# The order of the loads and of the modulation at the beginning, and the gated MLP of layer 1 without VectorE

## The chip, the core and the metric

The kernel runs on one core of a Trainium2 chip. It is one program with five instruction streams: TensorE (PE, matrix products and transposes), VectorE (DVE), ScalarE (ACT), GpSimd (POOL) and SyncE (SP, which only starts DMAs here). The streams meet at semaphores; each engine works through its own list in order. The metric is the device time of one execution in microseconds, from the first to the last instruction and what lies around them.

## The reference, cut to what matters

Four layers work on x of shape (4, 512, 256) in float32. Layer 1 (index 0 in the code), which the change touches:

```python
m = silu(cond) @ w_ada + b_ada            # nine vectors of 256: shift, scale, gate for three parts
h = ln(x) * (1 + sc_msa) + sh_msa
x = x + window_self_attention(h) * g_msa  # windows of 128, 16 heads of 16
h = ln(x) * (1 + sc_mca) + sh_mca
x = x + topk_cross_attention(h, ctx) * g_mca   # 64 context rows, the 16 largest scores, then softmax
h = ln(x) * (1 + sc_mlp) + sh_mlp
u = h @ w_m1 + b_m1                       # 2048 columns
a, b = u[..., :1024], u[..., 1024:]
x = x + (silu(a) * b @ w_m2 + b_m2) * g_mlp
```

Layers 2 and 3 are of the same make with full self-attention (512 keys), softmax cross-attention over 64 rows, a gelu MLP with 1024 hidden columns and two gates. Their modulation is silu(cond) @ W_mod with six vectors. Layer 4 has a router, three experts and an output gate. Layers 1 to 3 each need their modulation vectors (`mod`), and layer 1's head needs W_mod of layers 2 and 3 only much later.

## The kernel before, in words

A phase i (0 to 11) is one batch element in one of the first three layers: i = 4 L + b. For each phase there is a "prepare" (norm, transposes, q and k in four chunks `qk(i, c)`, split into two parts by ScalarE and VectorE, put to DRAM scratch by SyncE), a core (the score tiles `tile`, their maxima on VectorE, the maxima back into the q stacks through `mT`, `m_ev` and `mget`, then `keys`, `exp`, `weigh`, `heads`) and two lanes h = 0, 1 of 256 rows each: out_s, residual, norm, query, cross-attention scores, top-k steps, pT, heads_x, out_x, residual, norm, the MLP units `up`, and `down`. Phase i + 1's preparation runs beside phase i.

The order of the instructions on each engine is not written by hand. `make_plan` (L208) adds each stage with an estimated time, the stages that it waits for, and a lane; `Plan.orders` (L120) walks through time as a list scheduler: it takes the stage that can begin first, and among those that begin within SLACK (0.2 us) of it on the same engine, the one with the longest way to the end, less what `behind` and the table HOLD (L187) add. HOLD has one number for an engine, a stage and a layer. BEHIND (L203) is a number for the top-k stages. Stages with a ScalarE table (`exp`, `up0`) are held back while a block of another table is open: once the first MLP unit of a lane (i, h) is placed, nothing with the exp table is placed until the last unit of that block.

The MLP of layer 1 has eight units for each lane, so 4 batches x 2 lanes x 8 = 64 in all. Unit u (`up`, L1272) computes two blocks of 128 hidden columns, u and u + 8, into the two halves of one PSUM bank. ScalarE's `gelu` (L1621) reads the first half, adds its bias and applies silu, and writes `hid`. VectorE's `mulb` (L1965) reads the second half, adds its bias and multiplies into `hid`:

```python
V.scalar_tensor_tensor(out=hid[:, h, u, :], in0=bank[:, R + h, HT:2 * HT], scalar=vecs[:, mv_:mv_ + 1],
                       in1=hid[:, h, u, :], op0=ALU.add, op1=ALU.mult).then_inc(hid_ok[h].sem, 1)
```

The next unit of the lane uses the same bank and waits for `hid_ok`; `down` (L1287) waits for the eighth.

The beginning, before: SyncE and ScalarE each issue half of the bias vectors and of w_ada. SyncE goes on with the context, all of x and W_mod of layer 2 (`ada_w[1]`); ScalarE goes on with the 17 loads of layer 1's early weights (`load_layer(ac, 0)`, L1523) and its two MLP weights (`load_late(ac, 0)`), and only then copies the transposed vectors out of PSUM, applies silu to cond and evicts the contexts (L1525 to L1535). TensorE transposes the vectors and the contexts (L1026 to L1036), then runs `ada(0)`, the modulation's 18 blocks of columns; `mod`, `gate_T`, `gate_ev` and `gate_put` bring the gates through TensorE and ScalarE to DRAM. `ada(1)` and `ada(2)` (12 blocks each) are one stage each and stand where the plan puts them: `ada(1)` ahead of `qk(0, 0)` and `ada(2)` ahead of the third chunk. `out_s` of phase 0 waits for all three gates.

GpSimd computes the norms' rstd, copies v, builds k_bd, multiplies biases by gates (`bg`, L974), and adds the biases to x (`addb`, L984).

## Time and profile before

| | us |
|---|---|
| median of 3 runs | 2037.27 (2034.44 to 2039.8) |
| the profiled execution's own time | 2031.13 |
| its span | 2029.3 |
| TensorE busy | 1813.0 (89%) |
| VectorE busy | 1263.9 (62%) |
| ScalarE busy | 773.9 (38%) |
| GpSimd busy | 242.4 (12%) |

The profile's page also has the busy share of each engine in 40 slices of 50.7 us:

```profile
PE   5777778878869899999999999999999998999998
...
DVE  2359787878888777668585785767767323131332
ACT  1133333333424435345364453644535322222321
POOL 1120011111011021020210202012021100000000
PEclk9688979979989999999999999999999969999999
DMA  8664105005003015113220231421310100100000
```

A digit is a tenth of the slice, PEclk the granted TensorE clock in tenths of full speed (2.4 GHz). Layer 1 ends near slice 15, layer 2 near 23, layer 3 near 34, layer 4 fills the rest.

### The profile page before, as it was taken

How to read it: one execution, taken by the hardware profiler on the slowest of the kernel's cores; microseconds unless marked ns; L12 is line 12 of the kernel's file. 1: busy time of each engine (PE TensorE's matmuls, PEld its weight loads, DVE VectorE, ACT ScalarE, POOL GpSimd, SP SyncE). 2: the span in 40 equal slices, each digit the busy share in tenths (PEclk: the TensorE clock that was granted, in tenths of full speed). 3: DMA queues.
4: the chain of work that ended last, by engine and by line, in shares of the span. 5: the costliest groups of instructions: out<-in, count | busy, mean ns of one | idle time of the engine just before them, and what ended most of it. 6: DMA issues, size and time to landing. Idle time of an engine off the chain costs nothing. (4 is left out here: it accounts for less than half of the span.)

```text
span 2029.3 us, 25681 instructions
## 1 busy us (share of the span) xinstructions
PE 1813.0 (89%) x9263; PEld 1113.7 (55%) x9263; DVE 1263.9 (62%) x3356; ACT 773.9 (38%) x1210; POOL 242.4 (12%) x379
## 2 busy tenths in 40 slices
PE   5777778878869899999999999999999998999998
PEld 5454645645545464544645446454564766567565
DVE  2359787878888777668585785767767323131332
ACT  1133333333424435345364453644535322222321
POOL 1120011111011021020210202012021100000000
PEclk9688979979989999999999999999999969999999
DMA  8664105005003015113220231421310100100000
GB/s 281 158 146 113 33 3 124 11 12 123 2 5 100 18 50 143 33 45 98 65 56 17 71 77 53 128 63 49 78 24 4 39 1 26 47 11 0 11 11 11
DMA packets 68972, 118.68 MB, mean 58 GB/s; under 512 B 8551, under 2 KB 28131, under 8 KB 68335
## 3 DMA queue, kind: packets, MB, share of 16 engines
q1 hardware_dynamic: 51533, 93.02, 18.2%
q10 hardware_dynamic: 17314, 24.02, 3.8%
q8 instruction: 74, 1.21, 0.3%
q14 instruction: 51, 0.42, 0.1%
HBM read 74.00 MB, written 39.87 MB: 56 GB/s over the span
## 5 line engine op out<-in xcount | busy, mean ns | idle before, releaser
L1592 ACT ACTIVATE probs<-bank 128x1024 f32<-128x1024 f32 x288 | 294.6, 1023 | 335.7 <-PE bank L1188 291.8
L1875 DVE TENSOR_REDUCE nm<-bank 128x2 f32<-128x1024 f32 x256 | 311.6, 1217 | 139.3 <-PE bank L1162 138.6
L1283 PE MATMUL bank<-hR_all,weights 128*128 128x256 f32 x1024 | 260.9, 402 | 29.8 <-DVE hid L1968 24.2
L1283 PEld LDWEIGHTS bank<-hR_all,weights 128*128 128x128 f32 x1024 | 193.6, 197 | 82.4 <-DVE hid L1968 37.3
L1047 PE MATMUL bank<-weights,hid 128*128 128x256 f32 x832 | 197.1, 392 | 6.2 <-DVE hid L1968 3.3
L1047 PEld LDWEIGHTS bank<-weights,hid 128*128 128x128 f32 x832 | 158.4, 195 | 39.2 <-issue 11.8
L1627 ACT ACTIVATE hid<-bank,vecs 128x256 f32<-128x256 f32 x192 | 83.9, 471 | 231.6 <-PE bank L1283 231.5
L1206 PE MATMUL bank<-probs,v_aug 128*32 128x512 f32 x1024 | 140.8, 623 | 9.8 <-ACT probs L1592 9.1
L1162 PE MATMUL bank<-k_stack,q_stack 56*128 56x512 f32 x512 | 125.2, 485 | 15.5 <-DVE nm L1875 15.0
L1188 PE MATMUL bank<-q_stack,k_stack 64*128 64x512 f32 x512 | 124.8, 484 | 9.4 <-ACT probs L1592 6.7
L1188 PEld LDWEIGHTS bank<-q_stack,k_stack 64*128 64x128 f32 x512 | 48.8, 187 | 134.8 <-issue 104.7
L1238 PE MATMUL bank<-k_bd,qT_all 128*128 128x512 f32 x192 | 112.9, 673 | 4.5 <-ACT hid L1618 3.8
L1909 DVE TENSOR_TENSOR bank<-bank,gate_rows 128x512 f32<-128x512 f32 x56 | 39.0, 696 | 117.2 <-issue 60.7
L2065 DVE SCALAR_TENSOR_TENSOR xn<-bank,pr,xn 128x256 f32<-128x256 f32 x48 | 23.2, 484 | 133.6 <-PE bank L1442 132.8
L1099 PE MATMUL bank<-hT,weights 128*128 128x512 f32 x192 | 103.8, 667 | 2.7 <-DVE split L1840 2.0
L1162 PEld LDWEIGHTS bank<-k_stack,q_stack 56*128 56x128 f32 x512 | 48.6, 186 | 100.9 <-DVE nm L1875 53.0
L937 POOL TENSOR_SCALAR var_eps_r<-mv_r 128x2 f32<-128x2 f32 x48 | 10.7, 224 | 771.3 <-DVE mv_r L1813 770.7
L1962 DVE RECIPROCAL p_tm_all<-bank 128x256 f32<-128x256 f32 x48 | 84.0, 1751 | 17.0 <-PE bank L1264 16.7
L1618 ACT COPY hid<-bank 128x512 f32<-128x512 f32 x96 | 55.6, 583 | 98.3 <-PE bank L1253 98.2
L996 POOL TENSOR_TENSOR x_all<-x_all,bg_rows 128x512 f32<-128x512 f32 x56 | 70.9, 1277 | 25.5 <-DVE xn L1817 15.4
L1571 ACT ACTIVATE split<-bank,vecs 128x512 fp32r<-128x512 f32 x48 | 32.9, 684 | 83.8 <-PE bank L1099 48.0
L1047 PE MATMUL bank<-weights,hR_all 128*128 128x256 f32 x192 | 53.6, 428 | 12.5 <-DVE hR_all L1963 12.5
(252 smaller groups left out, 2905.1 us busy)
## 6 DMA issues: line engine op xcount, KB each, us to landing
q_stack<-q_scratch SPq DMA_DIRECT2D x96, 192.0 KB, 4.6
k_stack<-k_scratch SPq DMA_DIRECT2D x96, 192.0 KB, 5.1
q_scratch<-split SPq DMA_DIRECT2D x24, 512.0 KB, 2.7
k_scratch<-split SPq DMA_DIRECT2D x24, 512.0 KB, 2.8
q_scratch<-split SPq DMA_DIRECT2D x24, 256.0 KB, 3.3
k_scratch<-split SPq DMA_DIRECT2D x24, 256.0 KB, 3.0
gate_rows<-gate_scratch SPq DMA_DIRECT2D x28, 128.0 KB, 3.2
q_stack<-m_rows SPq DMA_DIRECT2D x96, 32.0 KB
```

What stands on the lines that cost most here:

```text
L996: po.tensor_tensor(xh, xh, row.unsqueeze(1).to_broadcast([P, 2, C]), ALU.add).then_inc((xb_ok if j else xb0_ok)[h].sem, 1)
L1047: i = mm(bank[:, bk, t * C:(t + 1) * C], lhs(k, 2 * h + t), rhs(k), start=(k == 0), stop=(k == kn - 1))
L1099: ins = mm(bank[:, X, :], W[L]["qkv"][:, k, m * P:(m + 1) * P], hT[:, k, :], start=(k == 0), stop=(k == KC - 1))
L1162: ins = mm(bank[:, S + e, :], q_stack[rows[e], g, r, t * P:(t + 1) * P], k_stack[rows[e], g, r, :], start=True, stop=True)
L1188: ins = mm(bank[:, K + e, :], k_stack[rows[e], g, pair, c * P:(c + 1) * P], q_stack[rows[e], g, pair, :], start=True, stop=True)
L1206: ins = mm(bank[32 * j:32 * j + 32, O, :], v_aug[:, c, 4 * g + j, :], probs[:, j, :], start=(c == 0), stop=(c == KCH[L] - 1))
L1238: ins = mm(bank[:, R + h, :], qT[h][:, k, t * P:(t + 1) * P], k_bd[:, k, :, :], start=True, stop=(L != 2))
L1283: ins = mm(bank[:, R + h, e * HT:(e + 1) * HT], W[L]["m1"][:, k, m * P:(m + 1) * P], hR[h][:, k, :], start=(k == 0), stop=(k == KC - 1))
L1592: act(probs[:, 2 * pair:2 * pair + 2, :], bank[:, K:K + 2, :], ACT.Exp, scale=SCALE).then_inc(p_ok.sem, 1)
L1627: ins = act(hid[:, h, n, :], bank[:, R + h, e * HT:(e + 1) * HT], [ACT.Silu, ACT.Gelu_apprx_tanh, ACT.Gelu][L], bias=vecs[:, m:m + 1])
L1875: ins = V.tensor_reduce(nm[:, t, 4 * g + 2 * r:4 * g + 2 * r + 2], bank[:, S:S + 2, :], AX.X, ALU.max, negate=True)
L1962: link(V.reciprocal(sums, bank[:, R + h, HT:2 * HT]))
```

## The change

1. *The beginning.* The 17 early weight loads of layer 1 move from ScalarE's queue to SyncE's, behind x of batch 0. ScalarE issues the two MLP weight loads only behind the evictions of the contexts. The modulation of layers 2 and 3 is cut into four parts of three blocks each (ADA_PARTS), which the plan puts behind everything else that can start (behind=1000) and which, for layer 2, wait for `qk(0, 0)`. W_mod's result for layer 3 no longer waits for layer 2's gates, and its gate rows go through another tile (`rest_all`), which adds waits on the gates' DMA: in `gate_ev`, in `sc_ev` (n = 1 of phase 0) and in `norm_r` of phase 0. `out_s` of phase 0 waits for two gates in lane 0 and three in lane 1.
2. *The units of the gated MLP.* ScalarE's `gelu` reads both halves of the bank: silu of the first into `hid`, and the second with its bias (Identity) into `factor`, two buffers for each lane that lie in `p_tm`. GpSimd multiplies `hid` by `factor` (128 x 256, both in SBUF). The next unit's matmuls wait for ScalarE alone (`act_ok`), the second read of ScalarE waits for GpSimd's multiply of two units before, and `down` waits for GpSimd's last one.
3. *The order.* HOLD is another table, for all three layers, and BEHIND goes from [10, 60] to [60, 60]. `mulb` is a stage of GpSimd (0.68 us in the plan) and no more one of VectorE.

```diff
--- before.py
+++ after.py
@@ -71,6 +71,7 @@
 MAX_ROW = 56
 NPH = 3 * NB
 M_DELAY = [1, 1, 1]
+ADA_PARTS = [1, 4, 4]
 WEIGHT_LOADS = [4 + 5 + 8, 2 + 4 + 5 + 8, 2 + 8 + 2 + NX]
 
 
@@ -185,22 +186,21 @@
 
 
 HOLD = {
-    ("A", "ev_a", 0): 40, ("A", "ev_a", 1): -60, ("A", "ev_r", 1): -60, ("A", "ex", 1): -70, ("A", "exp", 2): -100,
...
+    ("A", "exp", 2): -115, ("A", "hi", 1): 10, ("A", "m_ev", 2): -20, ("A", "px", 2): -5, ("PE", "down", 0): 60,
...
 SLACK = 0.2
-BEHIND = [10.0, 60.0]
+BEHIND = [60.0, 60.0]
 STAGGER = 1
 LAG = {"PE": 0.21, "V": 0.13, "A": 0.13, "G": 0.15, "S": 0.1}
 
@@ -293,12 +293,12 @@
         def norm(j):
             p.add(ln, "V", "mom_r", (i, j, h), 1.1, [("V", "res", i, j - 1, h)])
             p.add(ln, "G", "rstd_r", (i, j, h), 1.07, [("V", "mom_r", i, j, h)])
-            p.add(ln, "V", "norm_r", (i, j, h), 0.67, [("G", "rstd_r", i, j, h)])
+            p.add(ln, "V", "norm_r", (i, j, h), 0.67, [("G", "rstd_r", i, j, h), ("S", "gate_put", 1)])
             p.add(ln, "G", "addb", (i, j, h), 1.23, [("V", "norm_r", i, j, h), ("G", "bg", i, j)])
             p.add(ln, "PE", "tr_r", (i, j, h), 0.6, [("V", "norm_r", i, j, h)])
             p.add(ln, "A", "ev_r", (i, j, h), 0.9, [("PE", "tr_r", i, j, h)])
 
-        p.add(ln, "PE", "out_s", (i, h), 1.9, [("V", "heads", i, NQ - 1), ("V", "res", i - 1, 2, h), ("A", "gate_ev", 2)])
+        p.add(ln, "PE", "out_s", (i, h), 1.9, [("V", "heads", i, NQ - 1), ("V", "res", i - 1, 2, h), ("A", "gate_ev", 1 + h)])
         residual(0, ("PE", "out_s", i, h))
         norm(1)
         p.add(ln, "PE", "query", (i, h), 1.92, [("A", "ev_r", i, 1, h)])
@@ -309,7 +309,7 @@
             free = [("A", "q", i, h), ("G", "kbd", i)] if n == 0 else [("A", "sc_ev", i, h, 0) if L == 0 else ("V", "smax", i, h, 0)] if n == 1 else [("A", "px", i, h, n - 2)]
             p.add(ln, "PE", "scores", (i, h, n), 1.0 if L < 2 else 1.48, free + ([("A", "px", i, 0, 3)] if STAGGER and L == 0 and h and n == 0 else []))
             if L == 0:
-                p.add(ln, "A", "sc_ev", (i, h, n), 0.5, [("PE", "scores", i, h, n), ("V", "top_mask", i, h, n - 2)])
+                p.add(ln, "A", "sc_ev", (i, h, n), 0.5, [("PE", "scores", i, h, n), ("V", "top_mask", i, h, n - 2), ("S", "gate_put", 2 * h)])
             else:
                 p.add(ln, "V", "smax", (i, h, n), 1.33, [("PE", "scores", i, h, n), ("PE", "pT", i, h, n - 2)])
 
@@ -340,25 +340,26 @@
         residual(1, ("PE", "out_x", i, h))
         norm(2)
         for u in range(UNITS_UP[L]):
-            p.add(ln, "PE", "up", (i, h, u), 1.83, [("V", "mulb", i, h, u - 1) if L == 0 else ("A", "gelu", i, h, u - 1)] if u else [("A", "ev_r", i, 2, h), ("A", "load", L, 1) if batch(i) == 0 else None])
-            p.add(ln, "A", "gelu", (i, h, u), 0.45 if L == 0 else 0.8, [("PE", "up", i, h, u)], table=f"up{L}", block=(i, h))
+            p.add(ln, "PE", "up", (i, h, u), 1.83, [("A", "gelu", i, h, u - 1)] if u else [("A", "ev_r", i, 2, h), ("A", "load", L, 1) if batch(i) == 0 else None])
+            p.add(ln, "A", "gelu", (i, h, u), 0.85 if L == 0 else 0.8, [("PE", "up", i, h, u), ("G", "mulb", i, h, u - 2)], table=f"up{L}", block=(i, h))
             if L == 0:
-                p.add(ln, "V", "mulb", (i, h, u), 0.4, [("A", "gelu", i, h, u)])
-        last = ("V", "mulb", i, h, HIDC - 1) if L == 0 else ("A", "gelu", i, h, UNITS_UP[L] - 1)
+                p.add(ln, "G", "mulb", (i, h, u), 0.68, [("A", "gelu", i, h, u)])
+        last = ("G", "mulb", i, h, HIDC - 1) if L == 0 else ("A", "gelu", i, h, UNITS_UP[L] - 1)
         for t in range(2):
             p.add(ln, "PE", "down", (i, h, t), 3.62, [last])
         residual(2, ("PE", "down", i, h, 1))
 
     for L in range(3):
-        p.add("Y", "PE", "ada", (L,), 15.0 if L == 0 else 10.0, [("S", "ada_load"), ("A", "gate_ev", 1)] if L == 2 else [("A", "gate_ev", 0)] if L else [])
-        p.add("Y", "V", "mod", (L,), 1.2 if L == 0 else 0.9, [("PE", "ada", L)])
+        for n in range(ADA_PARTS[L]):
+            p.add("Y", "PE", "ada", (L, n), 15.0 if L == 0 else 2.2, ([("S", "ada_load"), ("A", "gate_ev", 0)] if L == 2 else [("A", "gate_ev", 0), ("PE", "qk", 0, 0)] if L else []) if n == 0 else [], behind=1000.0 if L else 0.0)
+        p.add("Y", "V", "mod", (L,), 1.2 if L == 0 else 0.9, [("PE", "ada", L, ADA_PARTS[L] - 1)])
         p.add("Y", "PE", "gate_T", (L,), 0.4, [("V", "mod", L)])
         p.add("Y", "A", "gate_ev", (L,), 0.8, [("PE", "gate_T", L)])
         p.add("Y", "S", "gate_put", (L,), 0.8, [("A", "gate_ev", L)], lag=2.5)
         if L == 0:
-            p.add("Y", "S", "ada_load", (), 1.4, [("PE", "ada", 0)], lag=12.0)
+            p.add("Y", "S", "ada_load", (), 1.4, [("PE", "ada", 0, 0)], lag=12.0)
     for n in range(WEIGHT_LOADS[0]):
-        p.add("Y", "A", "load", (0, n), 1.6, [] if n else [("PE", "ada", 2)], lag=8.0)
+        p.add("Y", "A", "load", (0, n), 1.6, [] if n else [("PE", "ada", 2, ADA_PARTS[2] - 1)], lag=8.0)
     prepare(0)
     for i in range(NPH):
         if i + 1 < NPH:
@@ -515,7 +516,7 @@
         p_two = sb("p_two", [P, T])
 
         gate_tm = [rest_all[0:NB, :, :].rearrange("b h t -> b (h t)"), xn[0:NB, 0:2, :].rearrange("b t c -> b (t c)"),
-                   xn[0:NB, 2:4, :].rearrange("b t c -> b (t c)")]
+                   rest_all[0:NB, 1, :]]
 
         bank = ctx.enter_context(nc.psum_tensor("bank", [P, 8, T], F32))
 
@@ -581,6 +582,8 @@
         score_sb = [[hR_all[:, h, :, :].rearrange("p k t -> p (k t)"), rest_all[:, h, :]] for h in range(2)]
         qT = [qT_all[:, h, :, :] for h in range(2)]
         p_tm = [p_tm_all[:, h, :] for h in range(2)]
+
+        factor = [[p_tm[h][:, n * HT:(n + 1) * HT] for n in range(2)] for h in range(2)]
 
         def p_turn(L, h, n):
             return rest_all[:, h, :] if L > 0 and n % 2 else p_tm[h]
@@ -802,6 +805,8 @@
                 sp.dma_start(xv[:, 0:NT - 1, :], a["x"][b, FULL, :].rearrange("(t p) c -> p t c", p=P)).then_inc(done, 16)
                 sp.dma_start(xv[0:SHIFT, NT - 1, :], a["x"][b, T - SHIFT:, :]).then_inc(done, 16)
                 sp.dma_start(xv[SHIFT:P, NT - 1, :], a["x"][b, 0:SHIFT, :]).then_inc(done, 16)
+                if b == 0:
+                    load_layer(sp, 0)
             for k in range(KC):
                 sp.dma_start(ada_w[1][k], kxn(ADA_SRC[1])[:, k, :]).then_inc(d_ada[1], 16)
             sp.wait_ge(const_r, 1)
@@ -999,11 +1004,15 @@
                 wait(var_r[h], i, j)
                 rstd_of(layer_of(i), h, var_eps_r, mv_r, rstd_r, rr_ok[h])
 
+            def mulb(i, h, u):
+                wait(act_ok[h], i, u + 1)
+                po.tensor_tensor(hid[:, h, u, :], hid[:, h, u, :], factor[h][u % 2], ALU.mult).then_inc(hid_ok[h].sem, 1)
+
             def rstd3(b, h):
                 po.wait_ge(var_a3.sem, var_a3.at(b, h + 1))
                 rstd_of(3, h, var_eps, mv, rstd, rstd_a3)
 
-            stages = {"rstd3": rstd3, "rstd_a": norm_a, "copy_v": copy_v, "ctx2": ctx2, "kbd": kbd, "bg": bg, "addb": addb, "rstd_r": norm_r}
+            stages = {"mulb": mulb, "rstd3": rstd3, "rstd_a": norm_a, "copy_v": copy_v, "ctx2": ctx2, "kbd": kbd, "bg": bg, "addb": addb, "rstd_r": norm_r}
             for stage, *args in ORDER["G"]:
                 stages[stage](*args)
             for b in range(1, NB):
@@ -1051,17 +1060,20 @@
 
             ADA_BANK = [B, R, R + 1]
 
-            def ada(L):
-                if L == 0:
-                    pe.wait_ge(cond_ok, 1)
-                else:
-                    pe.wait_ge(gT_ok, L)
-                pe.wait_ge(d_ada[L], 16 * KC)
-                for m in range(ADA[L]):
+            def ada(L, part):
+                if part == 0:
+                    if L == 0:
+                        pe.wait_ge(cond_ok, 1)
+                    else:
+                        pe.wait_ge(gT_ok, 1)
+                    pe.wait_ge(d_ada[L], 16 * KC)
+                n = ADA[L] // ADA_PARTS[L]
+                for m in range(part * n, (part + 1) * n):
                     for k in range(KC):
                         ins = mm(bank[:, ADA_BANK[L], m * NB:(m + 1) * NB], ada_w[L][k][:, m * P:(m + 1) * P], cond_s[:, k, :],
                                  start=(k == 0), stop=(k == KC - 1))
-                ins.then_inc(ada_ps, 1)
+                if part == ADA_PARTS[L] - 1:
+                    ins.then_inc(ada_ps, 1)
 
             def gate_T(L):
                 pe.wait_ge(mod_ok, L + 1)
@@ -1209,7 +1221,7 @@
             def out_s(i, h):
                 wait(hd_ok, i, KC)
                 if i == 0:
-                    pe.wait_ge(gT_ok, 3)
+                    pe.wait_ge(gT_ok, 2 + h)
                 wait(y_ok[h], i, 0)
                 tm_out(h, R + h, lambda k, t: work[:, k, t * P:(t + 1) * P], lambda k: W[layer_of(i)]["so"][:, k, :], KC, y_ps[h])
 
@@ -1276,7 +1288,7 @@
                         pe.wait_ge(d_late[L], 16 * N_LATE[L])
                     wait(hr_ok[h], i, 2)
                 else:
-                    wait(hid_ok[h] if L == 0 else act_ok[h], i, u)
+                    wait(act_ok[h], i, u)
                 for e in range(2):
                     m = u + e * HIDC if L == 0 else 2 * u + e
                     for k in range(KC):
@@ -1520,8 +1532,6 @@
 
             load_vecs(ac, 1)
             ac.dma_start(ada_w[0][0], kxn(ADA_SRC[0])[:, 0, :]).then_inc(d_ada[0], 16)
-            load_layer(ac, 0)
-            load_late(ac, 0)
             ac.wait_ge(vecs_ps, 1)
             nc.scalar.copy(vecs[:, :], bank[:, X, 0:NVEC]).then_inc(vecs_ok, 1)
             ac.wait_ge(vecs_ok, 1)
@@ -1532,6 +1542,7 @@
             for n in range(4):
                 ac.wait_ge(ctx_ps, n + 1)
                 nc.scalar.copy(ctxT[:, n // 2, n % 2, :], bank[:, A + n % 2, 0:NB * S2]).then_inc(ctx_ok, 1)
+            load_late(ac, 0)
             ac.dma_start(router_in[:, :], a["L3_xcond_router_b"].rearrange("(e o) -> e o", o=1), allow_slow_non_contiguous=True).then_inc(d_rb, 16)
 
             def gate_ev(L):
@@ -1540,6 +1551,7 @@
                     nc.scalar.copy(gate_tm[0][:, 0:2 * C], bank[0:NB, R, :])
                     nc.scalar.copy(gate_tm[0][:, 2 * C:3 * C], bank[0:NB, R + 1, 0:C]).then_inc(gT_ok, 1)
                 else:
+                    at_least(ac, d_gput, 16 * L - 16)
                     nc.scalar.copy(gate_tm[L], bank[0:NB, R + L - 1, :]).then_inc(gT_ok, 1)
 
             def to_feature(L, j, out, bk, b, done):
@@ -1605,6 +1617,8 @@
             def sc_ev(i, h, n):
                 wait(sx_ps[h], i, n + 1)
                 wait(px_tm[h], i, n - 1)
+                if i == 0 and n == 1:
+                    ac.wait_ge(d_gput, 16 * (1 + 2 * h))
                 nc.scalar.copy(score_sb[h][n % 2], bank[:, R + h, :]).then_inc(sx_sb[h].sem, 1)
 
             def ex(i, h, n):
@@ -1625,6 +1639,11 @@
                     n = u if L == 0 else 2 * u + e
                     m = VECS[f"m1{L}"][1] + n
                     ins = act(hid[:, h, n, :], bank[:, R + h, e * HT:(e + 1) * HT], [ACT.Silu, ACT.Gelu_apprx_tanh, ACT.Gelu][L], bias=vecs[:, m:m + 1])
+                if L == 0:
+
+                    wait(hid_ok[h], i, u - 1)
+                    m = VECS["m10"][1] + HIDC + u
+                    ins = act(factor[h][u % 2], bank[:, R + h, HT:2 * HT], ACT.Identity, bias=vecs[:, m:m + 1])
                 ins.then_inc(act_ok[h].sem, 1)
 
             def load(L, n):
@@ -1916,6 +1935,9 @@
             def norm_r(i, j, h):
                 wait(rr_ok[h], i, j)
                 wait(rT_in[h], i, j - 1)
+                if i == 0:
+
+                    dv.wait_ge(d_gput, 16 * 2)
                 normalise(h, x_of(batch(i)), mv_r, rstd_r, xr_ok[h])
 
             def smax(i, h, m):
@@ -1962,12 +1984,6 @@
                 link(V.reciprocal(sums, bank[:, R + h, HT:2 * HT]))
                 V.tensor_tensor(hR[h][:, k, :], bank[:, R + h, 0:HT], sums, ALU.mult).then_inc(ox_ok[h].sem, 1)
 
-            def mulb(i, h, u):
-                mv_ = VECS["m10"][1] + HIDC + u
-                wait(act_ok[h], i, u + 1)
-                V.scalar_tensor_tensor(out=hid[:, h, u, :], in0=bank[:, R + h, HT:2 * HT], scalar=vecs[:, mv_:mv_ + 1], in1=hid[:, h, u, :],
-                                       op0=ALU.add, op1=ALU.mult).then_inc(hid_ok[h].sem, 1)
-
             def wq():
                 dv.wait_ge(wq_ps, 1)
                 V.tensor_copy(wqT, bank[:, A, :].rearrange("p (m c) -> p m c", m=KC)).then_inc(wq_ok, 1)
@@ -2035,7 +2051,7 @@
             stages = {"mod": modulation, "wq": wq, "mom3": mom3, "norm3": norm3, "anchor": anchors, "now3": now3, "max3": max3, "pn3": pn3, "lg3": lg3, "pr3": pr3,
                       "mom_a": mom_a, "norm_a": norm_a, "lo": lo, "v": v, "vx": vx, "max": row_max, "m_two": max_two, "heads": heads,
                       "res": residual, "mom_r": mom_r, "norm_r": norm_r, "smax": smax, "top_max": top_max, "top_more": top_more,
-                      "top_mask": top_mask, "ox": ox, "mulb": mulb}
+                      "top_mask": top_mask, "ox": ox}
             for stage, *args in ORDER["V"]:
                 stages[stage](*args)
             w = W[3]
```

## Rows read from the trace of the kernel before

**Rows 1.** Busy time by stretch: length, engines busy (instructions), granted clock, DMA share, GB/s.
```profile
0.00:50.00 50.00, 28.34 (x142) 26.46 (x143) 14.58 (x38) 7.17 (x15) 8.78 (x39) 0.95 0.84 284
...
40.00:45.00 5.00, 4.68 (x33) 3.74 (x33) 0.78 (x3) 2.77 (x6) 0.00 (x0) 1.00 0.25 59
...
50.00:135.00 85.00, 64.05 (x414) 40.80 (x415) 33.47 (x63) 19.89 (x27) 7.47 (x10) 0.75 0.62 163
135.00:760.00 625.00, 511.25 (x2859) 334.41 (x2858) 508.35 (x2111) 223.15 (x355) 84.93 (x124) 0.91 0.21 51
...
760.00:1610.00 850.00, 813.12 (x4307) 443.21 (x4306) 586.95 (x863) 415.77 (x620) 124.41 (x177) 0.99 0.24 61
```

**Rows 2.** TensorE's waits, 135 to 760 us: us in total, times, longest.
```profile
PE bank L1283 <- DVE hid L1968: 24.2, 30, 1.8
PE bank L1041 <- DVE xn L1817: 15.6, 13, 2.7
```

**Rows 3.** Order of time, 18 to 72 us: start, us, engine, line, [idle before <-releaser].
```profile
18.76 0.86 DVE L1790 TENSOR_SCALAR xn<-xn,mv,rstd 128x256 f32<-128x256 f32 x2 [1.16 <-POOL rstd L931]
19.07 1.28 ACT L1526 ACT_TABLE_LOAD   x1 [19.07 <-issue]
...
22.92 1.09 PE L1035 MATMUL bank<-ident,xn 128*128 128x128 f32 x4 [6.76 <-ACT ctxT L1534]
...
23.80 15.36 PE L1062 MATMUL bank<-cond_s,weights 128*128 128x4 f32 x72
...
42.38 1.00 ACT L1555 ACTIVATE hT<-bank,mod 128x256 f32<-128x256 f32 x2
...
42.53 7.88 PE L1062 MATMUL bank<-cond_s,hid 128*128 128x4 f32 x48 [0.28 <-ACT rest_all L1541]
...
50.27 3.76 PE L1099 MATMUL bank<-hT,weights 128*128 128x512 f32 x4
...
57.41 5.70 PE L1062 MATMUL bank<-cond_s,weights 128*128 128x4 f32 x48
...
71.35 1.12 PE L1158 MATMUL bank<-k_stack,q_stack 56*128 56x128 f32 x8 [4.58 <-DMA k_stack<-k_scratch]
```

**Rows 4.** Order of time, MLP units: the first, an undisturbed one, the last.
```profile
219.49 0.47 ACT L1627 ACTIVATE hid<-bank,vecs 128x256 f32<-128x256 f32 x1
...
222.28 0.48 DVE L1968 SCALAR_TENSOR_TENSOR hid<-bank,vecs,hid 128x256 f32<-128x256 f32 x1
...
222.98 1.49 PE L1283 MATMUL bank<-hR_all,weights 128*128 128x256 f32 x3
...
242.44 0.47 ACT L1627 ACTIVATE hid<-bank,vecs 128x256 f32<-128x256 f32 x1 [2.07 <-PE bank L1283]
...
242.95 0.48 DVE L1968 SCALAR_TENSOR_TENSOR hid<-bank,vecs,hid 128x256 f32<-128x256 f32 x1 [2.59 <-ACT hid L1627]
...
243.49 1.99 PE L1283 MATMUL bank<-hR_all,weights 128*128 128x256 f32 x8 [1.08 <-DVE hid L1968]
245.52 0.47 ACT L1627 ACTIVATE hid<-bank,vecs 128x256 f32<-128x256 f32 x1 [2.60 <-PE bank L1283]
...
752.98 0.48 DVE L1968 SCALAR_TENSOR_TENSOR hid<-bank,vecs,hid 128x256 f32<-128x256 f32 x1 [0.76 <-ACT hid L1627]
```

**Rows 5.** Groups, 135 to 760 us: count, busy us, mean ns, idle before and its releaser.
```profile
L1968 DVE SCALAR_TENSOR_TENSOR hid<-bank,vecs,hid 128x256 f32<-128x256 f32 x64 | 30.8, 481 | 51.2 <-ACT hid L1627 50.7
L1627 ACT ACTIVATE hid<-bank,vecs 128x256 f32<-128x256 f32 x64 | 30.3, 473 | 132.5 <-PE bank L1283 132.4
...
L996 POOL TENSOR_TENSOR x_all<-x_all,bg_rows 128x512 f32<-128x512 f32 x24 | 30.4, 1278 | 8.7 <-DVE xn L1817 7.1 <-issue 0.9 <-POOL bg_rows L982 0.3
...
L968 POOL TENSOR_TENSOR k_bd<-kxT,head_mask 128x512 f32<-128x512 f32 x10 | 10.6, 1056 | 105.4 <-PE bank L1238 104.5 <-ACT kxT L1578 0.5
L982 POOL TENSOR_TENSOR bg_rows<-weights,gate_rows 128x256 f32<-128x256 f32 x10 | 7.4, 741 | 96.9 <-DMA gate_rows<-gate_scratch 96.9
```

**Rows 6.** The normalising line, whole span: count, ns min/median/max.
```profile
L1817 DVE TENSOR_SCALAR xn<-x_all,mv_r,rstd_r x96: 396/407/1364, 139.9 to 1688.9; 128x256 f32<-128x256 f32 x96
```

23 rows, old and new, of the table HOLD are left out of this document.

## The prediction

> **What bounds the kernel now.** I read the table of stretches first [rows 1]. From 760 to 1610 us TensorE is busy for 813 of 850 us at a granted clock of 0.99: there TensorE's own work sets the time, and only the order of the work could move it. The first 50 us and the 85 us behind them are different: TensorE is busy for 64 of 85 us at a clock of 0.75. Layer 1 (135 to 760 us) has TensorE busy for 511 and VectorE for 508 of 625 us, so neither fills it. The waits of TensorE in that stretch [rows 2] name VectorE nearly everywhere, and the gated MLP's multiply first: 24.2 us ahead of the next unit's matmuls (L1283), then 15.6 us for a normalised tile, and smaller ones. Layer 1 is thus a chain through VectorE with TensorE idle beside it. The change touches the first 135 us and this chain.
>
> **The beginning.** The order of time [rows 3] shows four late steps.
> 1. ScalarE copies the vectors only behind a table load at 19.07 us, which waited for nothing but its own queue, which had been issuing the weights' DMAs. The second pair of context transposes on TensorE starts at 22.92 us because of it, and ada(0) (15.4 us) behind them at 23.80. The other input of those transposes is VectorE's normalised context, ready at 18.76 + 0.86 = 19.6 us. Once load_layer(0) is SyncE's and load_late(0) stands behind the evictions, VectorE is what ends last: transposes at 19.7, ada(0) at 20.6. That gives 3.2 us.
> 2. ScalarE's last feature eviction ends at 43.4 us. TensorE starts the first q/k matmuls only at 50.27 us, because ada(1) holds it for 7.9 us. The change puts ada(1) behind qk(0,0) in four parts of three blocks of columns each: qk(0,0) can start at 43.4 - 3.2 = 40.2 plus a hop, 10 us earlier than before.
> 3. ada(2) holds TensorE from 57.4 to 63.1 us, with the third q/k chunk behind it. This was partly hidden behind the put's DMA; I take 1 us.
> 4. The first score tile starts at 71.35 us, behind the stacks; with steps 1 to 3 it starts near 60.5.
>
> What is paid back: ada(1) and ada(2) are 7.9 + 5.7 = 13.6 us of TensorE that must still fit before out_s. The 85 us stretch has 85 - 64 = 21 us of idle TensorE [rows 1], the planner starts a part only where nothing better can start, and a part is a quarter, at most 2 us. Most of it hides; a part that begins just before critical work costs up to 2 us, and I charge 1 us in all. Moved queues: SyncE now issues 17 DMAs ahead of x(1) to x(3) and W_mod. Nobody needs these before qk(0,0); the DMA engines are busy for 84% of the first 50 us, and for 25% from 40 to 45 us [rows 1]: these loads end at about 41 us in the present kernel. The bytes are the same, and layer 1's early weights (2.6 MB) stand ahead of the late ones (3 MB) now. By the 284 GB/s of the first stretch [rows 1] everything up to them (2.4 MB ada, 0.3 context, 0.5 x, 2.6 weights) lands about 20 us after it is issued, at 25 to 30 us, ahead of 40. The second modulation load (1.5 MB, 4 to 5 us) is now in flight when the first put is issued; 1 us. The new waits on the gate's put (norm_r, sc_ev, gate_ev) are met tens of us before their instruction, if the plan is near the truth. Sum: -10 - 1 - 1 + 1 + 1, rounded to **-10 us**; bounds -14 (all hidden, better clock) and 0 (the head start is lost in the stack and max round trips of phase 0).
>
> **The MLP units.** One undisturbed unit reads so [rows 4]: ScalarE 242.44 to 242.91, VectorE 242.95 to 243.43, matmuls at 243.49 for 1.99 us, ScalarE again at 245.52: 3.08 us a unit, 1.08 of it TensorE idle. In the new form ScalarE does the second read itself, an ACTIVATE of the same shape at 0.473 us [rows 5] in the place of VectorE's 0.481, with no hop between them. An undisturbed unit is therefore no shorter. What goes is lateness. In the first unit of the trace [rows 4] the multiply starts 2.3 us after its input is ready, since VectorE was inside a top-k step, and the next matmuls start at 222.98 in the place of about 220.6. I took this difference for all 64 multiplies, from 222.28 to 752.98 us (64 of them, the first and the last in [rows 4]): 19 us in all, half of the units none, the largest 2.3 and 1.9. Each of the eight sections (two halves by four batches, 25 to 30 us each) is serial, and the planner lets no exp of another lane in while one is open, so this is time of the path; TensorE has other work behind a few. I take **-15**.
>
> Second, VectorE is relieved of 30.8 us of work and of the 50.7 us that it sat in front of a multiply waiting for ScalarE [rows 5], with everything of the other lanes queued behind. Some of this returns: TensorE's other waits on VectorE in layer 1 are the 15.6 us [rows 2] and seven smaller sums that continue that list, 57 us together. But most of the idle time lies inside the sections, where exp is barred and the top-k of the other half soon runs dry. VectorE's share falls by 30.8 / 508 = 6%; between 0 and 57 us I take **-6**, the low end, nearest to that share.
>
> Against it: the last multiply of a section is on the path to down, 0.73 us on GpSimd (the row of the same 128x256 form, L982: 0.741 us mean [rows 5]) for 0.48 us, 8 x 0.3 = 2 us; before units 2 to 7 ScalarE waits for GpSimd's multiply of two units ago, hidden by a slack of a whole 3.08 us unit. GpSimd's queue also holds the eps and rstd of the norms, addb (1.28 us, L996) and the bg rows; when one of these stands ahead of the last multiply it costs about 1 us, 4 in all. ScalarE gets 64 x 0.473 = 30 us more, on an engine busy for 223 of 625 us [rows 1], inside sections where it is idle. So **+6**. Sum of the MLP: -15 - 6 + 6 = **-15 us**, bounds -45 and +40 (rivals).
>
> At one place a rule of the Trainium skill speaks against the change. The row first: VectorE's normalising TENSOR_SCALAR takes 407 ns in the median and 1364 ns at most [rows 6]; the excess is about one addb of GpSimd (1.28 us), and the two overlap in time. The page "SBUF — State Buffer", section "Who interferes with whom", says that GpSimd shares a pair of SBUF ports with VectorE, held for a whole instruction, and that VectorE's instructions with two SBUF inputs or in a two-port mode are blocked meanwhile. The trace agrees, with that 1364. By that rule each of the 64 multiplies may hold up a norm or a top-k subtraction or mask by up to 0.73 us.
>
> **The rest.** HOLD, BEHIND and the planner's order change in all layers. Between 760 and 1610 us TensorE is idle for 37 us, the most that a better order could give; a worse one can lose as much. I take 0 and keep +-8 in my range. Work per engine is otherwise unchanged, layer 4 too.
>
> **Sum.** Against the profiled execution's own 2031.1 us (span 2029.3): -10 - 15 = 2006. The median of the runs shown is 2037.3, 6 us above it, with runs of 2034 to 2040; the changed kernel's median is then **2012 us**.
>
> **Rivals.**
> A. *GpSimd's in-order queue becomes the wait (slower).* Its place: mulb(u) stands behind bg (which waited 96.9 us for gate_rows over 10 instructions, 9.7 each) or k_bd (104.5 us over 10) [rows 5]. ScalarE then cannot read the second part of unit u+2, and the whole section stops. Price: 9.7 - 3.1 of slack = 6.6 us per hit; once in each of 8 sections 53 us, 2012 + 53 = 2065. It decides from the point at which the loss exceeds the 25 us gained, four hits. For it: GpSimd's waits are long and set by DMAs and other lanes. Against it: the planner orders by expected start, so that a long wait is normally put behind a ready multiply. Typical, with six hits, 2052; chance 0.13.
> B. *The MLP gives nothing*: lateness only moves from VectorE's queue to GpSimd's and ScalarE's, and only the beginning counts: 2037 - 10 = 2027. Chance 0.17.
> C. *VectorE was the true limit of layer 1*: the 81.5 us of work and blocked time return to top-k and maxima. If half of it shows, with the lateness in it, 2037 - 10 - 41 = 1986. For it: VectorE is the releaser of nearly every wait in [rows 2]; against it: in the sections exp is barred. Chance 0.12.
> D. *The head start is lost* in phase 0, which waits for DMA round trips, and only the MLP's 15 stay: 2022. Chance 0.08.
> E. *The multiplies block VectorE.* All 64 by 0.73 us would be 47 us. But the norms, which run right beside GpSimd's addbs, have their median (407 ns) next to their minimum (396) [rows 6], so more than half of them lose nothing; one multiply in four at half its length is 16 x 0.5 = 8 us on the path: 2020. Chance 0.06. The page above is the rule for it.
> The forecast has 0.44, with its own range of 2002 to 2021.
>
> **How the numbers follow.** 0.3% (6 us) is about what a measurement of this kernel can tell from no change. Faster by more (below 2031): the forecast, C, D and E nearly whole, most of B: 0.77. Within: part of B and the mild end of A, 0.09. Slower: most of A and an order of the later layers that fits badly, 0.14. The range of 8 in 10 reaches from 1988 (into C) to 2043 (into A).
>
> **What would show it.** ada(0) starts near 20.6 us and qk(0,0) near 40.3; the first score tile near 60; the eight sections last 24 to 26 us each with no late unit, ending some 25 us earlier at the last one; VectorE's busy time falls by 31 us, ScalarE's rises by 30 and GpSimd's by 47. Wrong it is if ScalarE's wait ahead of the second read names GpSimd's hid with more than a few us (A), if the sections keep their length (B), or if the first out_s is not some 10 us earlier than now (D).

## The result and the profile after

The changed kernel takes **1982.12 us** in the median (1979.03 to 1986.87), the kernel before 2035.86 beside it: ratio 0.9735, 95% interval 0.9707 to 0.9764. It is 54 us faster where I forecast 24 and reached down to 1988. The profiled execution has a span of 1983.3 us against 2029.3. Of these 46 us TensorE's idle time gave 33 (216 to 183) and its busy time 13 (1813.0 to 1800.2 for the same 9263 matmuls), most of the latter through the granted clock (mean 0.943 to 0.948, by whose ratio 1813 us fall by 10; an estimate).

The stretches of [rows 1] in the changed kernel, with the boundaries moved to the same points of the work (columns as there):
```profile
40.00:45.00 5.00, 4.57 (x14) 2.53 (x14) 0.06 (x1) 0.98 (x2) 0.00 (x0) 1.00 0.90 295
50.00:135.00 85.00, 68.55 (x464) 48.31 (x464) 38.24 (x74) 19.99 (x29) 11.18 (x18) 0.74 0.66 168
135.00:720.00 585.00, 491.91 (x2788) 319.38 (x2789) 474.89 (x2033) 239.86 (x408) 127.67 (x179) 0.92 0.21 51
720.00:1593.00 873.00, 835.23 (x4367) 462.63 (x4366) 590.25 (x881) 423.76 (x633) 129.16 (x186) 0.98 0.24 61
```
TensorE idles for 93 us from 135 to 720 us, for 114 in the longer stretch of before.

TensorE's waits, 135 to 720 us (us in total, times, longest), against [rows 2]:
```profile
PE bank L1295 <- ACT p_tm_all L1646: 13.3, 24, 1.2
PE bank L1050 <- DVE xn L1836: 9.1, 8, 2.0
PE bank L1265 <- DVE p_tm_all L1978: 9.0, 7, 2.7
```
The first line of before, 24.2 us behind VectorE's multiply, is 13.3 us behind ScalarE's second read. The wait for a normalised tile fell from 15.6 to 9.1 us.

The order of time in the beginning, against [rows 3]:
```profile
18.75 0.86 DVE L1809 TENSOR_SCALAR xn<-xn,mv,rstd 128x256 f32<-128x256 f32 x2 [1.16 <-POOL rstd L936]
19.67 1.12 PE L1044 MATMUL bank<-ident,xn 128*128 128x128 f32 x4 [5.25 <-DVE xn L1809]
...
39.27 1.02 ACT L1567 ACTIVATE hT<-bank,mod 128x256 f32<-128x256 f32 x2
40.43 3.75 PE L1111 MATMUL bank<-hT,weights 128*128 128x512 f32 x4 [1.20 <-ACT hT L1567]
...
61.02 1.03 PE L1170 MATMUL bank<-k_stack,q_stack 56*128 56x128 f32 x8
```
The context transposes wait for VectorE at 19.67 us (22.92 before), the first q/k matmuls start at 40.43 (50.27), the first score tile at 61.02 (71.35).

An MLP unit, against [rows 4]:
```profile
282.20 0.47 ACT L1641 ACTIVATE hid<-bank,vecs 128x256 f32<-128x256 f32 x1 [1.61 <-PE bank L1295]
282.58 0.47 ACT L1646 ACTIVATE p_tm_all<-bank,vecs 128x256 f32<-128x256 f32 x1
...
283.10 1.99 PE L1295 MATMUL bank<-hR_all,weights 128*128 128x256 f32 x8
283.12 0.73 POOL L1009 TENSOR_TENSOR hid<-hid,p_tm_all 128x256 f32<-128x256 f32 x1 [2.20 <-ACT p_tm_all L1646]
285.13 0.47 ACT L1641 ACTIVATE hid<-bank,vecs 128x256 f32<-128x256 f32 x1 [1.48 <-PE bank L1295]
```
The second ACTIVATE starts 0.38 us after the first, before that one's 0.47 us are over. The unit takes 285.13 - 282.20 = 2.93 us, 3.08 before.

Groups, 135 to 720 us, against [rows 5] (count, busy us, mean ns, idle before and its releaser):
```profile
L1009 POOL TENSOR_TENSOR hid<-hid,p_tm_all 128x256 f32<-128x256 f32 x62 | 45.9, 741 | 142.9 <-ACT p_tm_all L1646 142.9
L1641 ACT ACTIVATE hid<-bank,vecs 128x256 f32<-128x256 f32 x62 | 29.3, 473 | 102.3 <-PE bank L1295 102.3
L1646 ACT ACTIVATE p_tm_all<-bank,vecs 128x256 f32<-128x256 f32 x62 | 28.9, 466 | 0.0
```
GpSimd's multiply waits for ScalarE only, and ScalarE's second read never waits for GpSimd.

The granted clock in 40 slices of the span, before and then after:
```profile
PEclk9688979979989999999999999999999969999999
```
```profile
PEclk9687989899999899998999999999999999999999
```
The 6 in the 33rd slice of before is gone. That slice is the end of layer 3. The stretches of 20 us there, before:
```profile
1640.00:1660.00 20.00, 18.54 (x62) 11.16 (x61) 6.55 (x14) 4.75 (x11) 0.00 (x0) 0.67 0.00 1
1660.00:1680.00 20.00, 16.16 (x98) 8.08 (x98) 10.59 (x13) 4.87 (x9) 0.00 (x0) 0.75 0.00 1
```
and in the changed kernel:
```profile
1600.00:1620.00 20.00, 19.72 (x88) 12.05 (x88) 9.61 (x17) 8.95 (x23) 0.00 (x0) 1.00 0.00 0
1620.00:1640.00 20.00, 17.64 (x156) 12.81 (x156) 15.62 (x28) 3.88 (x7) 1.23 (x3) 1.00 0.01 2
1640.00:1660.00 20.00, 19.74 (x87) 17.16 (x88) 3.65 (x9) 9.18 (x20) 3.22 (x3) 0.83 0.00 0
```
The low clock isn't gone altogether: before, the four stretches from 1620 to 1700 us have 0.81, 0.67, 0.75 and 0.83; in the changed kernel one stretch has 0.83, and its neighbours 1.00.

### The profile page after: what moved, and what is told of

The parts are those of the page before. It is cut to its first block and busy times, and to the rows that moved or that the text cites. A ratio compares the mean times of both kernels' runs of the same rounds, so it can differ in the third digit from the quotient of the medians.

```text
span 1983.3 us, 25752 instructions
## 1 busy us (share of the span) xinstructions
PE 1800.2 (91%) x9263; PEld 1109.0 (56%) x9263; DVE 1235.7 (62%) x3292; ACT 798.0 (40%) x1274; POOL 290.7 (15%) x443
## 5 line engine op out<-in xcount | busy, mean ns | idle before, releaser
L1295 PE MATMUL bank<-hR_all,weights 128*128 128x256 f32 x1024 | 256.6, 399 | 18.3 <-ACT p_tm_all L1646 13.3
L1200 PE MATMUL bank<-q_stack,k_stack 64*128 64x512 f32 x512 | 130.4, 506 | 11.2 <-ACT probs L1604 8.8
L1174 PE MATMUL bank<-k_stack,q_stack 56*128 56x512 f32 x512 | 121.0, 468 | 16.3 <-DVE nm L1894 14.4
L1250 PE MATMUL bank<-k_bd,qT_all 128*128 128x512 f32 x192 | 106.0, 637 | 4.1 <-ACT hid L1632 2.0
L1859 DVE SCALAR_TENSOR_TENSOR split<-bank,vecs,split 128x512 fp32r<-128x512 f32 x48 | 35.8, 746 | 63.5 <-ACT split L1583 63.2
L1009 POOL TENSOR_TENSOR hid<-hid,p_tm_all 128x256 f32<-128x256 f32 x64 | 47.4, 740 | 149.1 <-ACT p_tm_all L1646 149.1
```

The lines of the kernel that those rows point to most:

```text
L1174: ins = mm(bank[:, S + e, :], q_stack[rows[e], g, r, t * P:(t + 1) * P], k_stack[rows[e], g, r, :], start=True, stop=True)
L1200: ins = mm(bank[:, K + e, :], k_stack[rows[e], g, pair, c * P:(c + 1) * P], q_stack[rows[e], g, pair, :], start=True, stop=True)
L1250: ins = mm(bank[:, R + h, :], qT[h][:, k, t * P:(t + 1) * P], k_bd[:, k, :, :], start=True, stop=(L != 2))
L1295: ins = mm(bank[:, R + h, e * HT:(e + 1) * HT], W[L]["m1"][:, k, m * P:(m + 1) * P], hR[h][:, k, :], start=(k == 0), stop=(k == KC - 1))
```

## The experiments

Three things changed together: the beginning (B), the units (U) and the planner's table with BEHIND (T). The first eight kernels take them apart.

The kernel before was measured again beside each batch of runs. Its medians are 2032.55 (e1 to e4), 2035.21 (e5 to e8), 2033.21 (f), 2033.97 (g) and 2034.57 (h). So a difference of two medians from different batches carries some 3 us of this, and the ratios, each taken within its batch, are the safer measure.

**e1**, B alone.
```
 ADA_PARTS = [1, 4, 4]   # and the moved loads and waits
 HOLD, BEHIND, up / gelu / mulb: as before
```


> The kernel before with the new beginning alone (loads, modulation in parts, gate tiles and their waits); old HOLD and BEHIND, old MLP units. Parts theory: the first out_s about 8 us earlier, as in the whole change, and this stays to the end: 2036 - 8 = 2028. Order theory (the new HOLD and BEHIND carry the gain, and a changed structure under the old table is badly ordered): the 8 us are lost again, 2032 to 2045.

Measured 2020.84, ratio 0.9937 (0.9915 to 0.9959): -13 us, where 8 were expected here and 10 in the forecast.

**e2**, U alone, under the old table.
```
-  p.add(ln, "V", "mulb", ..., 0.4, ...)
+  p.add(ln, "G", "mulb", ..., 0.68, ...)   # with mulb, gelu, up and factor of the change
```


> The kernel before with the new MLP units alone (ScalarE reads both halves, GpSimd multiplies); old HOLD, old beginning. Parts theory: sections shorter by 2.8 us each as in the whole change (22.6 us), VectorE 31 us less busy, 2036 - 25 = 2011. Order theory: within 8 us of before. VectorE theory (its freed time is worth more than the sections): 2036 - 40 = 1996.

Measured 2038.26, ratio 1.0034 (1.0012 to 1.0056): slightly slower. The order theory holds, and neither gain came. Its eight MLP sections (the units of one lane, from the first silu to the last) are shorter all the same: 181 us in all, 200 before.

**e3**, B and U, old table.


> The whole change except for HOLD and BEHIND, which stay the old ones. Parts theory: sum of the two before it, about 2003, and layers 2 and 3 as before; the remaining 20 us to the changed kernel are HOLD's, most of it in layers 2 and 3 (11 us by the residuals' times). Order theory: 2025 or more. If HOLD is worth nothing: 1982.

Measured 2023.61, ratio 0.9958 (0.9934 to 0.9983): 3 us above e1, and 20 above the sum of parts.

**e4**, T alone.
```
-    ("A", "ev_a", 0): 40, ("A", "ev_a", 1): -60, ...
+    ("A", "exp", 2): -115, ("A", "hi", 1): 10, ...
-BEHIND = [10.0, 60.0]
+BEHIND = [60.0, 60.0]
```


> The kernel before with only the new HOLD and BEHIND tables. Parts theory: layer 1 is ordered for another structure and loses up to 10, layers 2 and 3 gain 11 as in the changed kernel: 2025 to 2036. Order theory: 2036 - 30 = 2006.

Measured 2018.16, ratio 0.9937 (0.9917 to 0.9957): between the two theories. The table alone is worth 13 to 14 us.

**e5**, B and T.


> The new beginning with the new HOLD and BEHIND, and the old MLP units (VectorE multiplies). Additive theory (beginning -13, HOLD -13 as measured alone): 2007. Interaction theory (the new table fits the new units, and without them layer 1 is badly ordered): 2012 or more. If the units bring nothing in the whole change: 1985.

Measured 2014.15, ratio 0.9885 (0.9855 to 0.9914): the interaction theory.

**e6**, U and T.


> The new MLP units with the new HOLD and BEHIND, and the old beginning. Additive theory (+6 and -13 as measured alone): 2026. Interaction theory (units and table belong together, the beginning adds its 8 to 13 us): 1990 to 1996.

Measured 1991.96, ratio 0.978 (0.9751 to 0.981): the interaction theory again. So B gains 4 to 15 us in every company (e4 to e5, e2 to e3, e1; by the ratios e4 to e5 is 11), and 10 beside U and T (e6 to the changed kernel). U gains 32 us beside B and T (e5 to the changed kernel) and 26 beside T alone (32 by the ratios), but costs 7 and 3 us under the old table (e2; e1 to e3). The gain of U depends on T.

**e7**, the changed kernel with the old entries for layer 3 (third index 2) alone, and **e8**, the kernel before with the new entries for layer 3 alone.


> The changed kernel, with the HOLD entries of layer 3 (index 2) taken from the old table. Tail theory (in the kernel before, TensorE is granted 1.2 GHz for parts of 1620 to 1700 us, and the new entries of layer 3 end that): 15 us of it are lost, 1997, and the slow stretch is back at 1590 to 1670 us. Other theory (the gain is made in layers 1 and 2): within 5 us of 1982.

> The kernel before, with the HOLD entries of layer 3 (index 2) taken from the new table and nothing else. Tail theory: 2033 - 15 = 2018, as with the whole new table, without the slow stretch at 1620 to 1700 us. Other theory: 2030 to 2036.

Measured 2032.62 (0.9983, 0.9958 to 1.0009) and 2036.76 (1.0009, 0.999 to 1.0028). Layer 3's entries are worth 50 us in the one kernel and nothing in the other; the tail theory had said 15 for both. Where these lie is seen from the time at which TensorE has done a given share of its matmuls, summed from the view of stretches in steps of 10 us (worked out, us; f3 and g3 are told of below):
```
share        35%   50%   65%   80%   85%   90%   end
before       722  1007  1283  1552  1642  1773  2029
e4           724  1003  1278  1561  1655  1765  2018
e8           726  1007  1289  1572  1667  1777  2030
e2           709   989  1280  1553  1639  1772  2026
e6           698   977  1251  1530  1624  1731  1988
changed      691   978  1249  1525  1620  1729  1983
e7           688   968  1266  1542  1638  1771  2030
f3           707   984  1270  1546  1641  1750  2006
g3           696   992  1277  1558  1652  1761  2015
```
From 85% to 90% the kernels with the old entries for layer 3 need 129 to 134 us, those with the new ones 106 to 110, whatever else they hold. That is the slice of the low clock: in the changed kernel TensorE is idle for 4 us there against 11, and the other 15 us are busy time. The clock, 0.97 for 0.89 in the mean of this stretch, makes some 10 of these 15 by its ratio (an estimate). In e4 and e8, which change nothing but the table, the clock of this stretch is 0.97 too. Ahead of it, up to 85%, the new entries cost e8 25 us and save the changed kernel 18 (e7). The units of e2 are 18 us ahead at 50% and have lost nearly all of it at 65%, in the second half of layer 2, where no instruction of theirs runs. (In the kernel before the last MLP unit of layer 2 runs at 1239 us, so that layer ends near slice 25 of the page and not near 23, as I wrote ahead of the prediction.)

A list is the order of one engine's instructions, as the planner writes it. The explanation offered itself in these lists. With B alone, TensorE's list for layers 2 and 3 is that of before to the last entry. With U (e2) another instruction comes next in 367 of 548 places of layer 2 and 464 of 548 of layer 3: a cost and a wait changed in layer 1, and the greedy planner writes the rest anew. So the code and its lists had to be parted. In the next four kernels the lists are those that another kernel's plan writes, and only the multiply is moved between VectorE's and GpSimd's list:
```
+    order[src] = [k for k in order[src] if k[0] != "mulb"]
+    moved = sorted((p.at[("A", "gelu") + k[2:]], k[1:]) for k in p.ops if k[1] == "mulb")
```


> The new units with the old beginning and the old table, but every engine runs the list that the planner wrote for the kernel before; each VectorE multiply is only moved to GpSimd's list, at the point where the planner has its activation end. e2 has the same code, and its plan, made with the new units' costs, names another next instruction on TensorE in 367 of 548 places of layer 2 and 464 of 548 of layer 3. Theory P (the units gain by themselves, some 14 us by e2's first half, and what a re-made plan does to layers 2 and 3 is a second effect): 2018 us (2010 to 2024), and layers 2 and 3 take what they took before. Rival U (the units do nothing for the total, whatever the order; their gain in layer 1 is given back later by an engine that they load): 2036 us (2030 to 2040).

Measured 2021.18, ratio 0.9942 (0.9922 to 0.9961): -12 us. The same code on the lists planned for it is e2, 17 us slower.

> The kernel before, run by the lists that the planner writes for e2 (old table, costs and waits of the new units), with the multiplies put back on VectorE's list. Theory P: the plan alone costs some 15 to 20 us in layer 3, and without the new units nothing gives that back: 2053 us (2042 to 2060). Rival U: the order is not it, 2035 us (2030 to 2040).

Measured 2070.18, ratio 1.0189 (1.0157 to 1.0222): the plan costs 37 us, twice what I had expected. The new units lose 17 us by the same change of lists (f1 to e2). The rest goes with a multiply on VectorE that this plan doesn't know of, for which TensorE waits 46.1 us here; f4 shows the same below.

> The changed kernel's code, run by the lists that the planner writes for e5 (new table, costs and waits of the old units), each multiply moved to GpSimd's list. Theory P: between e5's 2014 less the units' own 14 to 20 us, 1997 us (1990 to 2003); what is left to the changed kernel's 1982 is what the re-made plan gives. Rival U (the whole 32 us come from the units as such): 1982 us (1978 to 1987). Third reading (the whole 32 us come from the re-made plan): 2014 us (2009 to 2019).

Measured 2007.68, ratio 0.9878 (0.9846 to 0.991): 6.5 us below e5, and 1 by the ratios: not to be told from nothing.

> e5's code (new beginning, new table, old units), run by the lists that the planner writes for the changed kernel, the multiplies put back on VectorE's list where their activations end. Theory P: the units' own 14 to 20 us above the changed kernel, 1998 us (1992 to 2005). Rival U: no order helps the old units, 2014 us (2009 to 2019). Third reading (all is the plan): 1982 us (1978 to 1988).

Measured 2026.63, ratio 0.9964 (0.9946 to 0.9982), 45 us above the changed kernel: theory P had said 16. The four with their partners (medians, us; under the new table with the new beginning):
```
lists planned for            old units   new units
old units, old table            2034        2021
new units, old table            2070        2038
old units, new table            2014        2008
new units, new table            2027        1982
```
On lists made for VectorE's multiply the new units gain 6 to 13 us; on lists made for them, 32 to 45. TensorE's first wait in f4, 135 to 750 us, shows why:
```profile
PE bank L1306 <- DVE hid L1996: 43.6, 43, 2.2
```
A plan that knows of no multiply on VectorE puts maxima and top-k steps where the multiply would be due. In f4 the 64 multiplies start 43 us late in sum; 23 of these are behind a row maximum and 12 behind a top-k step (worked out from the order of time). TensorE waits 43.6 us for them, in the changed kernel 13.3 for ScalarE. So the 32 to 45 us are not the price of the old units on good lists of their own.

Two kernels on the changed kernel's lists ask whether it is VectorE's freedom or TensorE's wait.
```
 g1:  dv.tensor_tensor(hid[:, h, u, :], hid[:, h, u, :], factor[h][u % 2], ALU.mult)   # VectorE in the place of GpSimd
 g2:
-                    wait(act_ok[h], i, u)
+                    wait(hid_ok[h] if L == 0 else act_ok[h], i, u)
```


> The changed kernel's lists and both ScalarE reads, but VectorE does the multiply from SBUF, where f4 put it; TensorE still waits for the activations alone. If the gain is that the multiply is off TensorE's path (theory P): 1986 us (1981 to 1994), a few us above the changed kernel for VectorE's 64 extra operations of some 0.3 to 0.5 us. If the gain is VectorE's freedom (theory V): 2010 us (2000 to 2025), a good part of the way to f4's 2027.

Measured 1986.12, ratio 0.9777 (0.9746 to 0.9807).

> The changed kernel with one wait changed: a unit of layer 1 waits for GpSimd's multiply of the unit before, not for its activations, so VectorE stays free and the multiply is back on TensorE's path. Theory P: 56 unit steps longer by up to 0.74 us and the hand-over, some 0.9 each, less what TensorE fills with other work: 2010 us (2000 to 2030). Theory V: 1985 us (1981 to 1995).

Measured 2020.97, ratio 0.9937 (0.992 to 0.9954). VectorE may do all 64 multiplies for 4 us (9 by the ratios, whose intervals overlap), as long as TensorE doesn't wait for them; GpSimd's multiply put back on the path costs 39 us. Both are as theory P had it. The group of g1's multiply, 135 to 720 us:
```profile
L2002 DVE TENSOR_TENSOR hid<-hid,p_tm_all 128x256 f32<-128x256 f32 x61 | 25.7, 423 | 22.6 <-ACT p_tm_all L1659 22.1
```
A unit of g2 in the order of time:
```profile
284.23 0.47 ACT L1641 ACTIVATE hid<-bank,vecs 128x256 f32<-128x256 f32 x1 [2.41 <-PE bank L1295]
284.60 0.47 ACT L1646 ACTIVATE p_tm_all<-bank,vecs 128x256 f32<-128x256 f32 x1
285.14 0.72 POOL L1009 TENSOR_TENSOR hid<-hid,p_tm_all 128x256 f32<-128x256 f32 x1 [3.00 <-ACT p_tm_all L1646]
...
285.92 1.99 PE L1295 MATMUL bank<-hR_all,weights 128*128 128x256 f32 x8 [0.87 <-POOL hid L1009]
287.95 0.47 ACT L1641 ACTIVATE hid<-bank,vecs 128x256 f32<-128x256 f32 x1 [2.28 <-PE bank L1295]
```
3.72 us a unit for 2.93: 0.79 us by 56 steps is 44, the eight sections grow from 177 to 220 us, and 39 are measured. TensorE's waits, 135 to 760 us, in g2:
```profile
PE bank L1295 <- POOL hid L1009: 50.4, 45, 2.1
```
On these lists, what a unit loses in layer 1 is lost to the kernel.

**g3** and **g4** change one planned cost and no work.
```
 g3 (changed kernel):  p.add(ln, "G", "mulb", (i, h, u), 0.68 -> 0.74, ...)
 g4 (kernel before):   p.add(ln, "V", "mulb", (i, h, u), 0.4 -> 0.48, ...)
```


> The changed kernel with nothing changed but the cost that the planner books for GpSimd's multiply, 0.68 to 0.74 us; the lists of TensorE then name another next instruction in 418 of 548 places of layer 2 and 270 of 548 of layer 3. If the 25 us belong to the change, whatever the plan: 1982 us (1976 to 1990). If they belong to this table with this plan: 2000 us (1988 to 2020).

Measured 2017.09, ratio 0.9924 (0.9904 to 0.9943).

> The kernel before with the planned cost of VectorE's multiply 0.40 to 0.48 us; another next instruction in 233 of 548 places of layer 2, 4 of 548 of layer 3. If a small move of the plan costs little: 2034 us (2030 to 2040). If any re-made plan under a table that was not written for it loses: 2050 us (2042 to 2070).

Measured 2047.05, ratio 1.0054 (1.0033 to 1.0075). In both cases the corrected figure is the nearer one to the trace (0.741 and 0.481 us), and the kernel is slower, by 35 and 13 us. g3 is 5 us behind the changed kernel at 35% of the matmuls, with sections as short (178 us), and 32 behind at 85%.

That leaves the question how much of 54 us is a lucky pair of table and plan. **h1** and **h2** give each kernel a table from one and the same search.
```
 HOLD = { ... }   # another table, nothing else
```


> The changed kernel with another HOLD table, nothing else. The table was sought by random steps of 5 to 40 in its entries, keeping what makes the latest end in the planner's own lists (the largest value of its dictionary of ends) smaller: it fell from 1609 to 1585. If that figure, which is a plan's and no time of the chip, ranks plans rightly, this is some 20 us below the changed kernel: 1962 us (1952 to 1975). If it does not: 2005 us, as any re-made plan so far (1990 to 2040).

Measured **1964.07**, ratio 0.9646 (0.9593 to 0.97): the fastest of all, 18 us below the changed kernel.

> The kernel before with a table from the same search with the same number of steps (the plan's latest end from 1648 to 1619). If that figure ranks plans rightly: 2000 us (1988 to 2015), so 34 to 40 us above h1, which is what the beginning and the units are then worth under tables of the same making. If most of the change's gain was its table: within 15 us of h1. If the figure ranks nothing: 2045 us (2030 to 2080).

Measured 2016.85, ratio 0.9918 (0.9893 to 0.9943), 53 us above h1, where I had expected 34 to 40, and itself just above its range. With a table sought for it the kernel before wins 18 us, the changed one another 18. One pair is no proof. Each search set out from the kernel's own table (planned ends of 1609 and 1648 us), so a lucky start of the one would still be in h1, and h1's four runs lie 24 us apart. What the pair does show is that the 53 us outlast a change of both tables. In h1's page TensorE has the same matmuls in less busy time, and idles for 168 us:
```profile
PE 1789.2 (91%) x9263; PEld 1103.7 (56%) x9263; DVE 1224.7 (63%) x3292; ACT 797.1 (41%) x1274; POOL 288.9 (15%) x443
```

## Why the prediction was wrong

**The beginning: right.** -10 forecast; -13 alone (e1), -10 beside the rest (e6 to the changed kernel). Each start came within 0.6 us: 20.58 for ada(0) (20.6), 40.43 for qk(0,0) (40.3), 61.02 for the first tile (60.5).

**The unit's length: wrong in a small step.** I wrote that "an undisturbed unit is therefore no shorter", adding 0.473 us for the second read. Two ACTIVATEs on one engine are 0.38 us apart, and the hop from ScalarE to VectorE is gone: 2.92 us for 3.08, 0.16 by 56 steps is 9 us. ScalarE's busy time rose by 24 us and not by the 30 I had named, for the same reason. The Trainium skill has the rule on the page "Perfetto Trace Analysis", section "Optimizing Scalar/DVE Operations": an instruction's profiled latency holds a part for the write's acknowledgement that overlaps with the next instruction. The trace agrees in kind, with 0.38 for 0.47 us.

**Lateness: right in size, wrong in cause.** The eight sections, from the first to the last silu, sum to 199.9 us before and 177.3 in the changed kernel. These 22.6 us are 9 of the shorter unit and about 14 of lateness; I had 19 less what TensorE fills, 15. But I had it as the work of the units, and on the old lists they remove none: in f1 the sections fall to 191.0 us, which is the shorter unit alone. What the 56 steps hold above 56 of the shortest step is 27 us before and 27 in f1, 38 in e5 and 33 in f3, and 14 in the changed kernel (worked out). So nearly all of the lateness went with the lists written anew, 20 us of it from f3 to the changed kernel. That f1's -12 is near my -15 is luck: 9 of the 12 are the shorter unit, which I had at 0.

**VectorE's relief: small, as forecast.** I took -6, and rival C gave it up to 41 us. g1 puts the multiplies back on VectorE (25.7 us of work and 22.6 in front of them, where the kernel before had 30.8 and 51.2) and loses 4 us. C's time (1986) is near the result, but its cause isn't the one that acts.

**The +6 against it: too dear.** GpSimd's multiplies start 9.0 us behind their inputs in all 64 together. Of this 4.9 is a hand-over of 0.08 us each, and only four start over 0.15 us late (2.2 at most). TensorE waits 4.2 us for the last ones, where it waited 3.3 for VectorE's before, and ScalarE never waits (rival A, 0.13, didn't come).
```profile
L1056 PE MATMUL bank<-weights,hid 128*128 128x256 f32 x224 | 51.7, 384 | 4.2 <-POOL hid L1009 4.2
```

**Rival E, the shared ports: it acts, and costs little.** VectorE's normalising line has its old median, against [rows 6]:
```profile
L1836 DVE TENSOR_SCALAR xn<-x_all,mv_r,rstd_r x96: 373/407/1369, 132.7 to 1642.0; 128x256 f32<-128x256 f32 x96
```
In g1, where GpSimd multiplies nothing, the same line has a median of 408 ns and a longest of 1426. But this line meets GpSimd's addb and k_bd, and hardly ever a multiply: its longest ones run beside those, before and after. What a multiply does is seen at other instructions:
```profile
288.96 0.73 POOL L1009 TENSOR_TENSOR hid<-hid,p_tm_all 128x256 f32<-128x256 f32 x1
289.01 0.71 DVE L1901 TENSOR_TENSOR nm_two<-nm,nm_two 128x16 fp32r<-128x16 f32 x1
...
530.41 0.18 DVE L1901 TENSOR_TENSOR nm_two<-nm,nm_two 128x16 fp32r<-128x16 f32 x1
```
The same VectorE instruction takes 0.71 us beside the multiply and 0.18 without one. Seven VectorE instructions beside a multiply alone are over 0.1 us longer than the median of their kind, 2.6 us in all (worked out), against the 8 us of rival E. The rule of the Trainium skill that the prediction names (the page "SBUF — State Buffer", section "Who interferes with whom") agrees with these rows. No run shows whether TensorE paid for them.

**Rivals B and D** didn't come: the sections are shorter, and e1 keeps the whole head start to the end.

**The order: this term failed.** "HOLD, BEHIND and the planner's order ... I take 0 and keep +-8", bounded by TensorE's 37 us of idle time from 760 to 1610 us. Three things were wrong.
1. The bound left out layer 1 and the end. The table alone takes 131 us down to 110 (e4, 85% to 90%), at the end of layer 3. The sign of it stood in the page of before, a 6 in the 33rd slice; I looked only at stretches that ended at 1610 us. Just ahead of its low clock, and in its first 10 us, TensorE of before is never idle, and the other engines do little beside it:
```profile
1620.00:1630.00 10.00, 10.00 (x53) 7.11 (x52) 3.86 (x8) 4.54 (x16) 0.00 (x0) 1.00 0.01 2
1630.00:1640.00 10.00, 10.00 (x63) 9.95 (x62) 1.22 (x6) 0.77 (x4) 0.00 (x0) 0.63 0.00 0
...
1650.00:1660.00 10.00, 8.54 (x19) 3.85 (x18) 3.79 (x10) 1.98 (x5) 0.00 (x0) 0.50 0.00 0
```
At 0.50 the clock is on its lower level (1.2 of 2.4 GHz). Why it falls there is open; no run separates it.
2. I took the lists as fixed, and the new costs as a detail. They rewrite layers 2 and 3. Going from the kernel before by B and T (e5, -20), by U in e5's lists (f3, -6.5) and by the plan made anew for U (-25.7), the last is the largest term, and I had it at 0. Of this last step 16 us are won up to 35% of the matmuls (707 to 691 us), in layer 1, where the sections fall from 197 to 177 us. At 50% only 6 of them are left, at 65% it is 21: layers 1 and 2 both have a part in it.
3. I priced the units on the old order and added. On lists made for VectorE's multiply the total is of that size or less (f1 -12, f3 -6.5, for -15). But U and the plan are no sum: the same code gains 6 to 13 us there and 32 where its own plan comes with it (e5 to the changed kernel).

The direction and the beginning were right, and the total of the units near for the order that I had before me. Taken in this sequence, the 54 us are B 13, T 7 beside it (e1 to e5), U 6.5 in unchanged lists and 26 for lists planned for U: 52, and the rest is within the difference between batches of runs. Another sequence gives other shares, and the split of U's 32 is not sharp: by the ratios it is 1 and 29. I had 10, 0, 15 and 0.

Open stays which entries of the table raise the clock at the end of layer 3, how the 26 us of the lists planned for U divide between layers 1 and 2, and whether the 53 us between h1 and h2 hold for tables that were sought from another start.

## What to carry to other kernels

Where a greedy planner writes the lists of the engines, a change of work isn't one term but two: the work on the old lists, and the lists written anew, which here moved the time by -26, +17, +35 and +13 us for changes of layer 1's work or of one cost. Measure a change with frozen lists and with new ones, and never compare two forms of work under a table that was sought for only one of them. The planner's own latest end (no time of the chip) was a fair guide: over the fourteen kernels here that run a plan made for their own waits it goes from 1585 to 1660, and the measured median less that figure stays between 370 and 398 us. It knew what I had at 0: it puts the kernel before at 1648 and the changed one at 1609, and from e5 to the changed kernel it falls by 32.6 us, where the time falls by 32.0. It isn't exact. For the new table alone (e4) it gives +0.4 us where 14 were gained, and it has fixed costs and no clock; among the plans with an end between 1638 and 1650 the medians reach from 2014 to 2038. All these ends are worked out from the kernels' own planners. So it is cheap to look at it before a run, as I could have.

On a serial chain ask first what the next matmul waits for. To take GpSimd's multiply off TensorE's wait was worth 39 us; to take it off VectorE as well was worth 4. Both hold for the lists of the changed kernel.

## What was not expected of the hardware

Two ACTIVATEs from one bank, 128x256 each, start 0.38 us apart though each lasts 0.47. GpSimd's TENSOR_TENSOR of 128x256 f32 with both inputs in SBUF takes 0.72 to 0.74 us, VectorE's 0.42 (g1), and GpSimd's part was hardly needed for the gain. Beside a multiply of GpSimd a VectorE TENSOR_TENSOR of 0.18 us took 0.71, but all 64 multiplies lengthened VectorE's work by 2.6 us. The table and the lists alone move the granted clock at the end of layer 3: before, it is 0.67 and 0.75 over 40 us, and in the changed kernel only one stretch of 20 us there is below 1.00, with 0.83.
